# Two selective-scan layers with routed experts: GpSimd waits for the whole plan of tiles before it splits the second expert's weights

## What was changed

Ahead of the split of the second expert's weights (`e == 1`) GpSimd waits for `plan_done` instead of `rows_done`. The wait that stood at `e == 2` goes, since the earlier one covers it. No instruction of arithmetic and no transfer is added or taken away.

```diff
@@ -2808,8 +2808,6 @@
                     pool.wait_ge(w_have, 1)
                 load_weights(e)
                 if e == 1:
-                    pool.wait_ge(rows_done, 1)
-                if e == 2:
                     pool.wait_ge(plan_done, 1)
                 if e >= 2:
                     end_e = pool.value_load(plan_i[0:1, 3 * NJT + NE + e - 2:3 * NJT + NE + e - 1], min_val=0, max_val=NJ)
```

## The program it belongs to

```python
gate_logits = jnp.einsum('bsd,de->bse', x, gate_w) + gate_b
weights, indices = jax.lax.top_k(gate_logits, TOP_K)          # TOP_K = 2
weights = jax.nn.softmax(weights, axis=-1)
h = jnp.einsum('bsd,edh->ebsh', x, w1) + b1[:, None, None, :]  # 256 -> 2 * 1024
xh, gh = jnp.split(h, 2, axis=-1)
act = jax.nn.silu(gh) * xh
out_e = jnp.einsum('ebsf,efd->ebsd', act, w2) + b2[:, None, None, :]
out_e = jnp.transpose(out_e, (1, 2, 0, 3))
sel = jnp.take_along_axis(out_e, indices[..., None], axis=2)
return jnp.sum(sel * weights[..., None], axis=2)
```

## Baseline

| | us |
|---|---|
| measured, median of 3 | 1420.89 (1419.91 to 1421.42) |
| span of the profiled execution | 1418.7 |
| TensorE busy | 1272.5 (90%) |
| VectorE busy | 1090.1 (77%) |
| ScalarE busy | 804.2 (57%) |
| GpSimd busy | 791.7 (56%) |
| chain that ended last, by engine | PE 48%, DVE 25%, issue 12%, POOL 6%, ACT 5% |

### One profiled run, no edit

How to read it: one execution, slowest core, us unless ns; L and a number is a source line. 1 busy time by engine, 2 the same in 40 slices (tenths; PEclk the granted TensorE clock), 3 DMA queues, 4 the chain that set the end, 5 groups by cost and what they waited for, 6 DMA issues and landing times.

```text
span 1418.7 us, 40444 instructions
## 1 busy us (share of the span) xinstructions
PE 1272.5 (90%) x13336; PEld 1050.7 (74%) x13337; DVE 1090.1 (77%) x2560; ACT 804.2 (57%) x1861; POOL 791.7 (56%) x751
## 2 busy tenths in 40 slices
PE   4889999999999999999888799999999999999970
PEld 2456666666667666666678799999999999999960
DVE  4889999999999999899967877565566656565536
ACT  4667666666666776667545344444454544444436
POOL 3467666767675877788774615234072406152772
PEclk9899999999999999999968999999999999999996
DMA  6213432333443233322235231303012312202594
GB/s 211 81 31 120 135 109 93 96 119 119 135 135 120 84 113 117 123 88 81 87 146 189 72 121 34 121 27 122 30 54 94 105 51 76 72 30 63 134 210 162
DMA packets 90547, 145.73 MB, mean 103 GB/s; under 512 B 9376, under 2 KB 73376, under 8 KB 90336
## 3 DMA queue, kind: packets, MB, share of 16 engines
q1 hardware_dynamic: 75104, 97.03, 21.4%
q0 software_dynamic: 15072, 46.51, 11.2%
q10 hardware_dynamic: 288, 1.19, 0.2%
HBM read 103.03 MB, written 41.67 MB: 102 GB/s over the span
## 4 chain that ended last, share of the span: by engine, by line
PE 48%; DVE 25%; issue 12%; POOL 6%; ACT 5%; DMA 1%; DVEq 1%; SPq 0%; ACTq 0%; POOLq 0%
PE pe L1101 12%; PE pa L1101 12%; PE py L1126 11%; DVE arena L1691 5%; DVE arena L1730 4%; POOL arena L2631 3%; PE pa L676 2%; DVE arena L1738 2%; PE pm L853 2%; PE py L815 2%; DVE arena L1757 2%; DVE arena L1744 1%; PE pt L835 1%; DVE arena L1664 1%; DVE arena L1645 1%
## 5 line engine op out<-in xcount | busy, mean ns | idle before, releaser
L1101 PE MATMUL pe<-arena 128*128 128x128 f16 x3408 | 219.4, 220 | 26.0 <-issue 26.0
L1101 PEld LDWEIGHTS pe<-arena 128*128 128x128 f16 x3408 | 203.4, 98 | 31.3 <-issue 30.6
L1101 PE MATMUL pa<-arena 128*128 128x128 f16 x3408 | 218.8, 220 | 0.0
L1553 ACT ACTIVATE arena<-pe,arena 128x128 f32<-128x128 f32 x568 | 162.0, 371 | 79.8 <-PE pe L1101 78.9
L1101 PEld LDWEIGHTS pa<-arena 128*128 128x128 f16 x3408 | 201.5, 98 | 0.0
L1126 PE MATMUL py<-arena 128*128 (+1 forms) x1704 | 197.7, 273 | 1.3 <-DVE arena L2337 0.9
L1691 DVE SCALAR_TENSOR_TENSOR arena<-pa,arena 128x511 f32<-128x511 f32 (+2 forms) x240 | 178.9, 746 | 11.6 <-ACT arena L1199 5.5
L1126 PEld LDWEIGHTS py<-arena 128*128 128x128 f16 x1704 | 163.4, 98 | 19.6 <-issue 1.8
L2300 DVE SCALAR_TENSOR_TENSOR pm<-pa,arena 128x128 f32<-128x128 f32 x284 | 80.5, 352 | 98.7 <-ACT arena L1553 88.0
L1730 DVE TENSOR_TENSOR_SCAN arena<-arena,pe 128x512 f32<-128x512 f32 x128 | 148.8, 1204 | 3.2 <-issue 1.8
L2531 POOL TENSOR_SCALAR arena<-arena 128x1536 f16<-128x1536 f32 (+2 forms) x35 | 42.6, 1218 | 189.3 <-DVE arena L2337 184.1
(11 more groups left out here) (309 smaller groups left out, 2539.5 us busy)
## 6 DMA issues: line engine op xcount, KB each, us to landing
arena<-step_rows SPq DMA_DIRECT2D x64, 512.0 KB, 6.3
arena<-in_w_exp POOLq DMA_DIRECT2D x32, 768.0 KB, 4.8
arena<-queue SPq DMA_DIRECT2D x74, 129.5 KB, 2.1
answer<-arena SPq DMA_DIRECT2D x71, 128.0 KB, 1.7
arena<-in_x SPq DMA_DIRECT2D x16, 512.0 KB, 6.2
answer<-zeros SPq DMA_DIRECT2D x10, 512.0 KB, 4.8
arena<-h SPq DMA_DIRECT2D x9, 512.0 KB, 5.5
h<-arena SPq DMA_DIRECT2D x8, 512.0 KB, 3.0
```

The costliest lines, as they stand in the source:

```text
L1101: ins = pe.matmul(bank[:, f * P:(f + 1) * P], w_split[:, p, hl, d * 2 * FF + col:d * 2 * FF + col + P], x[:, r, d, :], start=(n == 0), sto ...
L1553: ins = e.activation(sg[:, half, f, :], GATE[half][:, f * P:(f + 1) * P], ACT.Silu, bias=b1a[:, bass.ds(ex_, 1), ff], scale=1.0 / S1)
```

## Measured

New time over old: 0.9963, so close to no change.

The kernel takes 1415.42 us (median of 9, 1411.9 to 1418.07) against 1419.91 us of the kernel before, measured beside it (median of 9). The ratio is 0.9963, 95% interval 0.9953 to 0.9974: faster by 5.3 us (3.7 to 6.7) by the ratio, 4.5 us by the two medians. The profiled execution has a span of 1414.4 us; that of before had 1418.7.

The account below looks back on a forecast made before the run. TensorE was taken as the bound at the start of the tile stream, standing still twice, the second time for the plan. 7.1 us won less 3.2 us given back leaves 3.9 us: 1417.0 us, range 1413.6 to 1419.8.

Parts of the forecast that it names:

- The main cause: Start of the tile stream: GpSimd's split slows the plan; two tiny plan steps take 3.17 us, and TensorE waits 5.64 us.
- the loop's entry: TensorE's wait of 5.64 us at 807.80: about 1.2 us was to stay for entering the loop.
- The plan ends near 798: With the split held back, the plan was to end near 798 instead of 806.08, before TensorE ran out of work.
- What is won: Start of the tile stream: first wait 1.5 us, second wait 4.4 us, next block at its usual clock 1.2 us; 7.1 us.
- What is given back: Turn at 831.65: the result from 825.53 comes only 3.4 us earlier, delaying the row fetch behind it; 3.2 us lost.
- 5 us of stretch: Split from about 798 to 823.5 runs over eight small VectorE steps moving the rows' starts, priced at 5 us extra.
- needed only near 860: Second expert's weights: wanted only near 860, so the later split is in time and the next load still fits.
- The sum: Whole kernel: 7.1 us won less 3.2 us given back leaves 3.9 us gained.
- the strongest way to the other side: Stretched steps stall TensorE at several turns, row fetches meet the later weight load: 1424 us; chance of slower 0.07.

## Looking back

### Why the forecast was right, and where its steps were not

**The main cause.** GpSimd's split of the second expert's weights held up the small VectorE steps that make the plan, and TensorE stood still until the plan was there. (A turn below is the pair of transpositions that opens a tile; turns are named by their time in the kernel before, and "ahead" is counted from the turn behind 780 us, which nothing of the change can touch.) In the kernel before, two steps of 0.2 us each took 3.17 us and ended with a GpSimd subtraction of 3.10 us. With the split behind the plan they take 0.38 us together, the plan is done at 797 instead of 806 us, and TensorE's waits of 1.51 and 5.64 us at the start of the tile stream become none and 0.69 us. The longer one was for the plan. The shorter one ended at 799.03, 0.10 us behind VectorE's copy of the last transpositions, which stood behind the stretched pair; the profile names no releaser for it. When 12 us of the same GpSimd work were put back ahead of the plan's end, and the split left behind it, the kernel took 1.0017 (1.0003 to 1.003) of the time of before: the gain was gone, and at the turn of 814.51, the first behind the loop's entry, TensorE was 0.5 us ahead where the changed kernel has 8.0. So it was the overlap, not the place of the split. The Trainium skill says in "SBUF — State Buffer", section "Who interferes with whom", that VectorE and GpSimd share one pair of SBUF ports, that the pair is locked for a whole instruction, and that VectorE asks for it with two SBUF inputs or in a two-port mode. The trace agrees: the stretched steps (pairs and single steps of 0.15 to 0.4 us alone, L2221, L2236, L2240, L2245, L2258, L2108) read and write SBUF alone and end within 0.3 us of a GpSimd instruction, while a step that reads PSUM (L2307) took 0.69 us with and without the split, and reductions over SBUF (L2238, 0.24 us) kept their length inside a GpSimd subtraction. Of VectorE's steps one or two pass at each change of GpSimd's instruction, and the next waits for its end: in the changed kernel L2246 and L2247 took 0.17 and 0.16 us behind a change at 809.8, and L2248 behind them 0.70 us against 0.17, up to the next change.

**The plan ends near 798.** Right: 797.2 us. TensorE indeed had it before it ran out of work, at 801.6.

**What is won: 1.5 us + 4.4 us + 1.2 us = 7.1 us.** Right in kind, low in size: 8.0 us. The wait of 1.51 us went. The mis-sized term is the loop's entry: 0.69 us stayed where 1.2 us was forecast, so 4.95 us were won there and not 4.4. The block of 24 matmuls behind the wait takes 1.53 us, where it took 2.74 us after 5.64 us of idle time, when the granted clock from 807.8 to 810.3 was 0.50 (1.2 GHz, the lower of the two levels); it is 1.00 (2.4 GHz) in the changed kernel. The block after it took 1.73 us and takes 1.52, a fifth of a microsecond that the forecast left out.

**What is given back: 3.2 us, at the turn that stood at 831.65.** The size was near (2.5 us by 867), the place and the way were wrong. By its own steps the size was 3.7 us: rows that come 3.4 us earlier, at a turn that already waited for them, let it start 3.4 us earlier, which leaves 3.4 won and not 3.9. The forecast put 5 us of stretch on the eight steps that move the rows' starts; they took 4.0 us against 1.5 us alone, so 2.5 us extra, and only 1.3 us more than in the kernel before, where the split already held the first of them up (1.34 us). It left out the steps of the first pick (for each token's first expert), one of which took 3.18 us instead of 0.39 because the split's last subtraction was under way. With its 5 us the forecast had the result of the tile before, which came at 825.53, only 3.4 us earlier; it came at 818.82, 7.9 us earlier by this count, and at the turn at 831.65 TensorE was 7.9 us ahead too. The loss fell two turns later, and by another way: VectorE's lateness pushed a fetch of rows back to 840.42, while the third expert's load ran (its last part was issued at 839.72). The chain of waits of the changed kernel shows it (start, length, what):

```profile
838.42 0.49 DVE arena L2337
...
839.14 0.35 SPq L588
...
840.42 4.44 DMA arena<-queue
844.85 0.23 issue
845.08 0.41 PE pt L1079 x2
```

The median fetch of rows takes 2.1 us, this one 4.44 us, and TensorE waited 1.33 us for it. The runs show that both parts are needed. With the pick steps one tile later, the step at 0.39 us and the load in its place, the fetch still took 3.3 us but came in time, TensorE kept 8.5 us and the kernel took 0.9918 (0.9902 to 0.9935) of before. With the step still at 3.18 us and the third expert's load moved from 824 to 856.5 us, the turn didn't wait either (7.8 us ahead, against 5.8).

**The slack of the second expert's weights ("needed only near 860").** Near for the kernel before, whose TensorE came to their first block of matmuls at 858.16. But the deadline moves forward with all that TensorE wins: in the changed kernel the block starts at 853.97, and with the split held back until all pick steps were done TensorE was there at about 850.7, while the split ended at 852.8, and waited 2.65 us. The change, with its split done by 822.7, is far from that.

**The sum.** Forecast 3.9 us, measured 5.3 us (3.7 to 6.7) by the ratio, 4.5 us by the medians, and 5.4 us by the trace; 1415.42 us lies in the forecast's range. That the total came near is in part luck, as what is given back came by a way that the forecast did not have: the terms that were off, 8.0 for 7.1 won and about 2.6 for 3.2 given back, both erred to the same side. The forecast of the strongest way to the other side, that stretched steps stall TensorE at several turns and all is given back, did not come about in the changed kernel; the run with added GpSimd work shows what it takes.

**What stays open.** The spans of the two profiled executions differ by 4.3 us only, because the changed kernel came to the turn behind 780 us 1.2 us later; the 14 us ahead of the change ran at a granted clock of 1.00 in the kernel before and 0.88 in the changed one, after waits for rows of 1.84 and 2.15 us. Five further profiled executions, of kernels that differ only behind this stretch and one of which is the kernel before with a short extra wait, had 0.88 there too, after waits for rows of 2.39 to 3.94 us, and came to the turn behind it at 780.59 to 783.21. So 0.88 does not need the change, and this turn moves by 2.6 us between executions of kernels that are alike up to there; why is open. And the run with the pick steps later and the one with the load later measured about 3 us faster than their traces show behind 780 us (11.7 against 8.5 us, 9.4 against 6.4). The profiled execution of the first was the slowest of its four, by 3.3 us, and was already 2.4 us late at that turn, so the 8.5 us of the trace are the firmer figure for it.

### What to carry to other kernels

Small VectorE steps that depend on each other and work from SBUF to SBUF don't belong beside long GpSimd instructions over SBUF: each may wait for a whole instruction, 3.1 us here for a step of 0.2 us. If another engine waits for the last of them, let GpSimd's bulk work start behind it, as far as its own deadline allows (here about 825 us by my estimate), and look at which steps it then meets instead. Where a late producer gates a fetch, see also what else moves on the DMA engines at its new time, since either one alone may be hidden.

### What the runs showed of the hardware that I had not expected

GpSimd hardly got slower from the steps that slipped in: its cast of 1536 columns took 1.47 us and its subtraction 3.10 us with and without VectorE's small steps. The few exceptions began with a VectorE step under way: a cast took 1.56 us, and a subtraction of 512 columns 1.39 us instead of 1.16. A copy of 8 numbers in one partition took 2.82 us beside it, while a reduction of 72 numbers one step earlier took 0.24 us inside the same GpSimd instruction. And the row fetch of 129.5 KB, 2.1 us as a rule, took 4.44 us beside a weight load of 768 KB (3.2, 3.3 and 4.5 us in three other places beside such a load).
